# Other units for the 32 down-weight items, and one store of h sums issued earlier

## The edit

The units in which the 32 w_down items are summed change, as does the place of one store in SyncE's program. Items per stretch of units, worked out from the two formulas: in units 16 to 30, 11 before and 10 after; in 31 to 39, 6 before (32, 33, 35, 36, 38, 39) and 4 after (31, 34, 36, 39); in 40 to 62, 15 before and 18 after. After the change the last stretch is 41, 42, 43, 44, 45, 47, 48, 49, 50, 52, 53, 54, 55, 57, 58, 59, 60, 62. The store of the h sums of item 14 (summed in unit 63) is issued at the end of unit 63's part of SyncE's program, ahead of `load_pb(2)`, `load_pa(2)` and `store_h(63)`; it was issued behind them.

```diff
-W_UNIT = [16 + 46 * k // (NWI - 1) for k in range(NWI)]
+W_UNIT = ([16 + 13 * k // 9 for k in range(10)] + [31, 34, 36, 39]
+          + [41 + 21 * k // 17 for k in range(18)])
+assert len(set(W_UNIT)) == NWI
...
                     if r == 3:
-                        if u in A_AT and u < NU - 1:
+                        if u in A_AT:
                             store_aw(A_AT[u])
...
             load_pb(2)
             load_pa(2)
             store_h(NU - 1)
-            store_aw(A_AT[NU - 1])
             load_pa(3)
             load_pb(3)
             load_pb(4)
             load_pa(4)
             load_aw(NA - 1)
             store_aw(NA - 1)
```

## The computation

```python
def _sparsify_2to4(h):
    g = h.reshape(B, S, I // 4, 4)
    _, idx = jax.lax.top_k(jnp.abs(g), 2)
    mask = (pos == idx[..., 0:1]) | (pos == idx[..., 1:2])
    return (g * mask).reshape(B, S, I)

x = x + layernorm(attn(layernorm(x)))   # attn: x @ (Wr + Wc) + bias, decay matrices, done as scans
h = silu(v @ w_gate) * (v @ w_up)       # v = layernorm(x), [rows, 2048] @ [2048, 8192]
x = x + layernorm(_sparsify_2to4(h) @ w_down)   # [rows, 8192] @ [8192, 2048]
```

## Where the time went without the edit

| what | before |
|---|---|
| time, median of 3 runs | 2729.24 us (2728.08, 2729.24, 2780.17) |
| the profiled execution's own time | 2719.84 us |
| its span, slowest core (6); all cores | 2718.3 us; 2707.4 to 2718.3 us |
| PE busy | 2556.0 us (94%) |
| DVE busy | 1289.3 us (47%) |
| ACT busy | 633.8 us (23%) |
| DMA | 590.84 MB, mean 217 GB/s |
| granted TensorE clock, mean of the core | 0.993 |

### One profiled run, no edit

One profiled execution on the slowest core, in us unless ns is written; L12 is line 12 of the kernel. 1 busy time (PEld: TensorE's weight loads), 2 busy tenths in 40 slices (PEclk: granted clock), 3 DMA queues, 4 the chain that ended last, 5 costly groups with the idle time before them and its releaser, 6 DMA issues.

```text
span 2718.3 us, 30881 instructions; the slowest of 8 cores (2707.4 to 2718.3 us)
## 1 busy us (share of the span) xinstructions
PE 2556.0 (94%) x11793; PEld 1169.8 (43%) x12032; DVE 1289.3 (47%) x1394; ACT 633.8 (23%) x860; POOL 136.2 (5%) x261
## 2 busy tenths in 40 slices
PE   0499999999999999899999999999989999999998
PEld 0244444444444444344444444444434444444443
DVE  7999889354555444545465454554200124200135
ACT  5787776211111111111111111111000001200003
POOL 1011000000000000000000000000000000000001
PEclk9999999999999999999999999999999999999999
DMA  9899767669999999999997887966798668985566
GB/s 196 166 187 201 180 140 135 149 150 231 219 233 222 223 214 227 220 228 214 237 227 163 221 203 209 230 174 183 239 303 292 229 226 283 330 296 230 232 232 217
DMA packets 128496, 590.84 MB, mean 217 GB/s; under 512 B 10208, under 2 KB 10208, under 8 KB 110944
## 3 DMA queue, kind: packets, MB, share of 16 engines
q1 hardware_dynamic: 62160, 386.98, 43.0%
q0 software_dynamic: 37008, 143.15, 32.2%
q10 hardware_dynamic: 29184, 58.72, 9.4%
HBM read 531.67 MB, written 167.77 MB: 257 GB/s over the span
## 4 chain that ended last, share of the span: by engine, by line
PE 78%; DMA 15%; DVE 4%; issue 2%; ACT 1%; SPq 0%; POOL 0%; DVEq 0%; ACTq 0%; POOLq 0%
PE ps L635 28%; PE ps L632 26%; PE ps L662 24%; DMA aw<-hsd 7%; DMA hcd<-ax 5%; DMA yb<-yd 1%; DMA pa<-hcd 1%; DMA bb_s<-bb 1%; DMA out<-ch 1%; DVE S L717 0%; PE ps L610 0%; DMA xt<-x 0%; DVE S L724 0%; DVE S L728 0%; DVE xt L741 0%
## 5 line engine op out<-in xcount | busy, mean ns | idle before, releaser
L635 PE MATMUL ps<-vT,wpk 128*128 128x512 bf16 x4096 | 1555.8, 380 | 9.7 <-ACT vT L966 0.8
L632 PE MATMUL ps<-vT,wpk 128*128 128x512 bf16 x3929 | 1493.3, 380 | 16.8 <-DVE h L786 16.8
L662 PE MATMUL ps<-pb,pa 128*128 128x512 bf16 x3512 | 773.3, 380 | 18.6 <-DMA pa<-hcd 11.7
L632 PEld LDWEIGHTS ps<-vT,wpk 128*128 128x128 bf16 x4096 | 400.8, 98 | 503.3 <-issue 22.6
L635 PEld LDWEIGHTS ps<-vT,wpk 128*128 128x128 bf16 x4096 | 401.1, 98 | 483.2 <-issue 3.4
L662 PEld LDWEIGHTS ps<-pb,pa 128*128 128x128 bf16 x3584 | 351.0, 98 | 440.7 <-issue 19.7
L786 DVE TENSOR_TENSOR h<-sg,ps 128x512 bf16<-128x512 f32 x256 | 175.1, 685 | 650.5 <-ACT sg L997 646.3
L997 ACT ACTIVATE sg<-ps 128x512 f32<-128x512 f32 x256 | 152.4, 596 | 1237.1 <-PE ps L635 1200.4
L818 DVE TENSOR_TENSOR ch<-ch,ps 128x512 f32<-128x512 f32 x64 | 43.8, 684 | 398.3 <-ACT ch L1026 225.6
L559 POOL DMA_DIRECT2D wpk<-gu x208 | 110.0, 534 | 1668.8 <-PE ps L635 1595.2
L1026 ACT COPY ch<-ps 128x512 f32<-128x512 f32 x64 | 36.8, 588 | 366.5 <-PE ps L662 366.5
(11 more groups left out here) (68 smaller groups left out, 1163.9 us busy)
## 6 DMA issues: line engine op xcount, KB each, us to landing
pb<-wdc SPq DMA_DIRECT2D x56, 2048.0 KB, 10.6
wpk<-gu POOLq DMA_DIRECT2D x208, 512.0 KB, 18.3
wf<-wd SPq DMA_DIRECT2D x32, 2048.0 KB, 19.8
wdc<-wo ACTq DMA_DIRECT2D x32, 1792.0 KB, 35.5
pa<-hcd SPq DMA_DIRECT2D x40, 1024.0 KB, 12.6
hsd<-h SPq DMA_DIRECT2D x64, 512.0 KB, 13.5
aw<-hsd SPq DMA_DIRECT2D x32, 1024.0 KB, 21.0
hcd<-aw SPq DMA_DIRECT2D x16, 1536.0 KB, 25.0
```

The source lines that it names most:

```text
L632: t.matmul(gp[q % 3], wp[:, 256 * k:256 * k + 128], mv, start=(k == 0), stop=(k == KT - 1), skip_group_check=True)
L635: mm = t.matmul(pp[q % 3], wp[:, 256 * k + 128:256 * k + 256], mv, start=(k == 0), stop=(k == KT - 1), skip_group_check=True)
L662: mm = t.matmul(bank[i], pa[n % NPB][:, c * G + rt * 128:c * G + rt * 128 + 128], pb[n % NPB][:, c * HD + q * 512:c * HD + q * 512 + 512], ...
```

## On the chip

New time over old: 0.9939, so faster.

| what | before | after |
|---|---|---|
| time, median of 19 runs each | 2729.05 us | 2713.22 us |
| ratio to before | 1 | 0.9939, 95% interval 0.9918 to 0.9961 |
| the profiled execution's own time | 2719.84 us | 2708.12 us |
| its span, slowest core; all cores | 2718.3 us; 2707.4 to 2718.3 us | 2706.6 us; 2684.7 to 2706.6 us |
| granted clock, mean of each core | 0.993 to 0.995 | 0.995 to 0.998 |

The change makes the kernel 0.6% faster; 2711 us were predicted. Some executions have cores of one die at a lower clock: ratios, verdicts and readings leave them out, only the medians are of all executions, and of the trace of the whole change on the second chip of the experiments (cores 2 and 3 at 0.984 and 0.987) only the cores 4 to 7 are read. The experiments ran on two chips, and each is compared with the kernel before on its own chip.

A forecast was written before the change was run, and what follows sets the result against it. TensorE was taken to bound the kernel, with only its waits and the clock behind them to win. 12 + 3 - 6 + 7 + 2 = 18 us, so 2729 becomes 2711 us, range 2695 to 2731.

The forecast's parts named there:

- Loads of h sums in units 31 to 41: Around 1000 to 1500 us: two of six w_down items leave, loads shorten, some 12 of TensorE's 16.8 us wait go.
- New waits where the items are dense: Units 41 to 45: five items in five units, buffer turnaround two units instead of three, 6 us of new waits.
- The reason for them: Units 41 to 45: a buffer's turnaround drops from three units to two, where two h-sum items also fall.
- The handover: Handover to the down product: store of item 14 leaves about 14 us sooner, line shortens by perhaps 7 of 11.7 us.
- The failed term: the clock: Granted clock: 3 of about 6 us lost around 1000 to 1500 us return, 2 us more behind the handover wait.
- The feared other way: Units 41 to 45: two-unit turnaround missed repeatedly, SyncE holds h transfers behind it, TensorE waits 30 us or more; 2745 us.

## Looking back

### Why the prediction was right in direction and size, and where it was off

The prediction was 2711 us for a kernel of 2729 us; measured were 2713.22 us, ratio 0.9939 (0.9918 to 0.9961). The main cause is the new spacing of the w_down items, which takes two of them out of the crowded units 31 to 39: with it alone the kernel took 2710.38 us beside 2720.15 us before on the same chip (ratio 0.9966, 0.9954 to 0.9978), and the whole change 2706.22 us (0.9954, 0.9940 to 0.9967). The last but one h-sum store, moved alone, gave a ratio of 0.9984 (0.9956 to 1.0012) on another chip: its share of the time is not shown.

- **Loads of h sums in units 31 to 41.** The prediction took 12 us off TensorE's 16.8 us wait for the h product, as two of six w_down items leave the stretch in which the DMA engines are full. It held and was a little low: VectorE's 42.3 us of waiting for h-sum loads before 1290 us became 1.6 us on the slowest core, none of TensorE's waits is left between 1000 and 1300 us, and the DMA share fell from 1.02 to 0.95. With the spacing alone VectorE waited 0.6 us for such loads on the slowest core of one chip; on another chip two of the eight cores kept one wait of 16 to 19 us.
- **New waits where the items are dense.** The prediction put 6 us on new waits in units 41 to 45, for a buffer that comes round after two units in place of three. They averaged 7.7 us over the cores, up to 12.3 us. On the slowest core they were 11.1 us, and only part of that is the buffer. The longest, 6.5 us, came from one slow w_down load: its buffer was free when it was issued, and it took 45.3 us. The other two, 1.0 and 3.7 us, came from slow stores: one took 49.49 us and the load behind it 18.77 us, 68 us together with two units of about 55 us at hand. VectorE waited 44.0 us in the three places.
- **The reason for them was only half right.** Two units are enough where no transfer is slow. With the dense items put in units 55 to 62, eight in a row, TensorE waited only 3.2 to 5.7 us for the h product, and the time was 0.9897 of before (0.9864 to 0.9930; two executions, on another chip).
- **What stood beside the slow transfers.** It is the load of a gate/up stripe (the weights of the gate and up products for one stripe of columns), eight transfers of 512 KB within about 22 us. On the slowest core of the kernel after, between 1200 and 1920 us, the four w_down stores that had all eight beside them took 39.2, 49.5, 40.2 and 45.9 us (the last made nobody wait: its buffer came round after three units); of the others one took 34.8 us, issued while such a store was still under way, two with part of a stripe beside them 22.1 and 23.6 us, and twelve 7.5 to 19.4 us. An h-sum load alone does not do it: the three stores issued 6 to 8 us behind one, with no gate/up load near, took 17.9, 13.8 and 18.2 us. The slow w_down load had both beside it, an h-sum load from 1322.46 us and gate/up loads from 1321.47 us; two w_down loads with a gate/up stripe only (issued at 1562.48 and 1669.84 us) took 18.9 and 21.5 us. So the new spacing hurts where a gate/up stripe and an h-sum item are loaded in one unit: in unit 43, and again in unit 47 (the third wait, outside the five units that the prediction named). This is read from the order in which transfers were issued; no run moved the stripe. It agrees with the Trainium skill, "DMA: Bandwidth & Descriptors", section "Issuing engines are not separate DMA queues": transfers issued by different engines run on the same 16 DMA engines and interleave; here the w_down stores come from ScalarE's program, their loads from SyncE's and the gate/up loads from GpSimd's.
- **The handover.** The prediction took 7 us off the line of store, load and load. The trace has it at 10.3 us for its first part where it had been 17.3 us, and the wait fell from 10.9 to 3.8 us in the mean of the cores. The shorter line is in every trace with the earlier store. What the wait gains by it is less sure: on another chip it was 8.7 us with the spacing alone and 5.6 us with the whole change, means of the same four cores, but 6.3 us in the kernel before; and with the earlier store and the dense items in units 55 to 62 it was still 7.7 us. The 7 us fitted the first chip, which is luck in part.
- **The failed term: the clock.** The prediction counted 3 us back in the middle and 2 us at the handover, 5 us in all; the waits and the span leave about 2 us. It read the granted clock of 0.98 over 300 us as 6 us of lost work. But that mean takes in the time in which TensorE stood waiting and had no work to lose: behind the load at the handover of the kernel before the granted clock was 0.50 in a stretch of the wait in which nothing ran.

```profile
1990.00:1992.00 2.00, 0.00 (x0) 0.00 (x0) 0.00 (x0) 0.00 (x0) 0.00 (x0) 0.50 0.84 270
...
1996.00:1998.00 2.00, 2.00 (x6) 0.76 (x5) 0.00 (x0) 0.00 (x0) 0.00 (x0) 0.50 1.06 311
```

The weight loads, one for each matmul, show the loss: 1323 in that window of the kernel before and 1390 in the same window of the kernel after, with no wait and a clock of 1.00; the 67 missing ones are 14.5 us at 300/1390 us each, of which 11.5 us are the waits for the h product and 3 us the clock. Those 3 us did come back there, but the new waits take clock in their turn: the window 1300 to 1600 us went from 0.99 to 0.98. Counted so over 1000 to 1600 us, in the mean of the cores, the clock cost some 4.4 us before and 2.6 us after, a gain of about 2 us where the prediction had 3. At the handover (1950 to 2050 us, where 464 weight loads fit) it cost 2.3 us before and 1.6 us after in the mean of the cores, 1.7 and 1.8 us on the two slowest: of the 2 us expected there less than 1 came back. What the clock cost behind one wait can be read from the weight loads in two windows of the kernel after on its slowest core:

```profile
1280.00:1330.00 50.00, 50.00 (x233) 22.67 (x232) 28.81 (x35) 7.73 (x12) 2.11 (x4) 1.00 0.75 185
1330.00:1380.00 50.00, 43.53 (x194) 19.23 (x193) 18.44 (x21) 6.43 (x9) 2.11 (x4) 0.93 1.00 211
```

39 of 232 weight loads are missing in the second, 8.4 us at 50/232 us each; 6.5 us of that is TensorE's idle time and about 1.9 us the lower clock (0.93, part of the window at the lower of its two levels, 1.2 GHz, in place of 2.4 GHz).

In sum the prediction took 13 us off the waits (12 and 7 less, 6 more) and they fell by 13.1 us in the mean of the cores, by two misses that cancel: 14.3 us in place of 12 went in the middle, and 7.7 us in place of 6 came. It took 5 us off the clock and 2 us went. That is why 18 us were forecast and 15.8 us measured.

The feared other way, 30 us of new waits and 2745 us, did not come: VectorE waited 44 us in the new places, but TensorE, which has three pairs of PSUM banks (the memory its products go to) to fill before it needs VectorE, only 11.1 us.

The slowest core decides the time, and it gained less than the mean: 11.7 us of span (2718.3 to 2706.6 us) where the mean gained 15.2 us. Cores now spread over 21.9 us, before over 10.9 us, and the four cores with 2702 us and more each have 8.9 us or more of waits for the h product.

### What to carry to other kernels

When background transfers fill the DMA engines, moving some of them to a quieter stretch is worth what the compute engine really waited in the crowded one, and no more; look for it in the waits of the engine in between, then in those of the bottleneck. Check the time round a buffer (store, load, use) in the place where the items go, with the durations of transfers issued beside each other and not with the median: here the median w_down store took 25.1 us and those that mattered 40 and 49 us, the median w_down load 17.9 us and the one that mattered 45.3 us. Look at what large loads fall into the same units, from every engine that issues them. Price the clock by the work missing from a window, less the wait itself, and count the waits that are added as well as those removed.

### What the runs showed of the hardware that was not expected

The same w_down store of 1792 KB landed in 7.5 us at the quickest and 49.8 us at the slowest within one execution of the kernel after (slowest core). The slowest, issued at 612.65 us, had a whole gate/up stripe beside it, and the quickest, at 1623.22 us, no gate/up load:

```profile
DMA to landing us min/median/max: 7.5/26.6/49.8
```

That is the answer for the store's source tile, between 600 and 1925 us. Chips differ by as much as this change moves: the kernel before took 2736.10 to 2745.09 us on one chip and 2716.91 to 2721.11 us on another.
